# Packing the first sequence's q and k in column halves from two DMA queues, with the layer weights loaded last

### What does this kernel compute?

```python
def _L0_attn_ref(x, Wq, bq, Wk, bk, Wv, bv, Wo, bo):
    B, S, E = x.shape            # 16, 512, 256
    H = N_HEADS                  # 16
    D = E // H
    q = (x @ Wq.T + bq).reshape(B, S, H, D)
    k = (x @ Wk.T + bk).reshape(B, S, H, D)
    v = (x @ Wv.T + bv).reshape(B, S, H, D)
    scores = jnp.einsum('bqnd,bknd->bnqk', q, k) / jnp.sqrt(jnp.float32(D))
    attn = jax.nn.softmax(scores, axis=1)
    out = jnp.einsum('bnqk,bknd->bnqd', attn, v)
    out = out.transpose(0, 2, 1, 3).reshape(B, S, E)
    return out @ Wo.T + bo
...
x = _layernorm(x + _L0_attn_ref(x, ...), axis=-1)
x = _layernorm(x + _L0_ffn_ref(x, ...), axis=-1)     # two layers
```

### Which lines change?

The packs of sequence 0 are cut by columns into a first half (0 to 255) and a rest (256 to 511). SP issues the first half of q for both `ot` in eight DMAs, then that of k for `ot` 0, then the rest of k and the rest of q; ACT issues the first half of k for `ot` 1 after its last part. PE waits for the first halves before unit 0, for the rest of k before unit 2, and for the rest of q before unit 8. ACT waits for each rest before it writes the parts of sequence 1 over them. The load of the next x stands ahead of the packs, and the loads of layer weights and raw weights behind them.

```diff
--- before.py
+++ after.py
@@ -112,6 +112,8 @@
     s_less = sem("less_part")
     s_vv = sem("v_evacuated")
     s_pack = [[sem(f"packed_{n}{i}") for n in "qk"] for i in range(2)]
+    s_first = [sem(f"first_packed_{n}") for n in "qk"]
+    s_rest = [sem(f"rest_packed_{n}") for n in "qk"]
     s_S = sem("scores")
     s_hm = sem("half_max")
     s_nm = sem("negmax")
@@ -179,6 +181,17 @@
     ORDER = part_count_order()
     LESS = [(i, part) for u in range(UNITS) for i, part in less_at_of(READY_AT, u)]
 
+    FIRST, REST = slice(0, SEQ // 2), slice(SEQ // 2, SEQ)
+    PACKED_REST = 16 * len(TERMS)
+    PACKED_FIRST = (PACKED_REST, 2 * PACKED_REST)
+
+    def first_pack(engine, which, ots, cols, signal):
+
+        for t, (of_k, of_q) in enumerate(TERMS):
+            part = of_k if which else of_q
+            engine.dma_start(qk8[0][which][16 * t:16 * t + 16, :, ots, cols], parts[which][:, part, ots, cols]
+                             ).then_inc(signal[which], 16)
+
     def units_of(n):
         return range(UNITS if exists(n) else LAST_LAG + 1)
 
@@ -212,13 +225,18 @@
         sp.wait_ge(s_bo, 5)
         for t in range(3):
             sp.dma_start(b_rows[t:t + 1], b_terms[0:1, t]).then_inc(s_bor, 16)
+        sp.wait_ge(s_pt, CT)
+        load_x(1)
+        sp.wait_ge(s_part, part_count(0, 1, 2))
+        first_pack(sp, 0, slice(0, CT), FIRST, s_first)
+        sp.wait_ge(s_part, part_count(0, 2, 2))
+        first_pack(sp, 1, slice(0, 1), FIRST, s_first)
+        sp.wait_ge(s_part, part_count(0, 3, 2))
+        first_pack(sp, 1, slice(0, CT), REST, s_rest)
+        first_pack(sp, 0, slice(0, CT), REST, s_rest)
         if W0 is not None:
             start_layer_loads(sp, W0, w, 0, s_w0)
             load_raw(sp, raw, w, 0, s_w0)
-        sp.wait_ge(s_pt, CT)
-        load_x(1)
-        for i in range(4):
-            pack(0, 0, i)
 
         def one(n, par, r):
             for u in units_of(n):
@@ -305,6 +323,8 @@
             which, ot = divmod(i, CT)
             if part == 0:
                 act.wait_ge(s_pt, 8 * n + 3 + i)
+                if n == 1:
+                    act.wait_ge(s_rest[which], PACKED_REST)
             else:
                 act.wait_ge(s_less, less_count(n, i, part - 1))
             nc.scalar.activation(parts[which][:, part, ot], B[ot][:], ACT.Identity,
@@ -330,6 +350,8 @@
         evacuate_xT(0)
         for i, part in ORDER:
             part_of_qk(0, i, part)
+        act.wait_ge(s_part, part_count(0, 3, 2))
+        first_pack(act, 1, slice(1, CT), FIRST, s_first)
         act.wait_ge(s_pz, 3)
         for j in range(2):
             evacuate_v(0, 0, j)
@@ -504,8 +526,12 @@
 
             U = UNITS * n + u
             if u == 0 and b == 0:
-                for of in s_pack[par]:
-                    pe.wait_ge(of, PACKED * (r + 1))
+                for of in s_pack[par] if n else []:
+                    pe.wait_ge(of, PACKED * (r + par))
+                for which in range(2) if n == 0 else []:
+                    pe.wait_ge(s_first[which], PACKED_FIRST[which])
+            if n == 0 and b == 0 and u in (TILES // 2, UNITS // 2):
+                pe.wait_ge(s_rest[1 if u == TILES // 2 else 0], PACKED_REST)
             qt, kt = u // TILES, u % TILES
             q8, k8 = qk8[par]
             need(pe, s_exp, 4 * U - 3 + b)
```

### What does the profiler show before the change?

How to read it: one execution, slowest core, us unless ns; L and a number is a source line. 1 busy time by engine, 2 the same in 40 slices (tenths; PEclk the granted TensorE clock), 3 DMA queues, 4 the chain that set the end, 5 groups by cost and what they waited for, 6 DMA issues and landing times.

```text
span 4326.6 us, 95802 instructions
## 1 busy us (share of the span) xinstructions
PE 4105.2 (95%) x36900; PEld 3352.3 (77%) x36960; DVE 3027.5 (70%) x5812; ACT 2963.4 (68%) x7337; POOL 2196.2 (51%) x2168
## 2 busy tenths in 40 slices
PE   5999999999999689999999999999999999999998
PEld 3777777777777468888888888877888888888886
DVE  3999999999999656566666666656666666666664
ACT  3666666666666467777777777767776777677775
POOL 3999999999999523333333333332333333333332
PEclk8999999999999899999999999999999999999999
DMA  6453445344533100000000000000000000000000
GB/s 102 66 77 63 67 66 78 63 63 70 74 62 53 46 28 14 14 16 19 16 14 16 19 16 14 17 32 16 21 19 28 19 24 19 28 19 24 19 24 24
DMA packets 174894, 159.03 MB, mean 37 GB/s; under 512 B 22160, under 2 KB 173416, under 8 KB 174440
## 3 DMA queue, kind: packets, MB, share of 16 engines
q1 hardware_dynamic: 174440, 152.91, 19.1%
HBM read 52.18 MB, written 25.17 MB: 18 GB/s over the span
## 4 chain that ended last, share of the span: by engine, by line
PE 44%; ACT 9%; issue 6%; DVE 3%; POOL 2%; SPq 0%; DMA 0%; POOLq 0%; DVEq 0%; ACTq 0%
PE b_X L1433 10%; PE b_F L1506 7%; PE b_M L1559 5%; PE b_F L1586 5%; PE b_S L1458 4%; PE b_S L1467 4%; PE b_M L1478 4%; ACT L1163 2%; PE b_M L1550 2%; PE b_S L1449 2%; ACT b_g L1163 2%; ACT b_PT L1201 1%; ACT L1169 1%; ACT b_hn L1079 1%; PE b_X L1535 1%
## 5 line engine op out<-in xcount | busy, mean ns | idle before, releaser
L1195 ACT ACTIVATE b_p<-b_S,b_nb,b_rn 128x256 f32<-128x256 f32 (+1 forms) x1024 | 537.2, 534 | 267.6 <-DVE b_nb L1245 264.3
L352 ACT ACTIVATE a_p<-a_S 128x512 f32<-128x512 f32 x1024 | 528.8, 603 | 274.3 <-PE a_S L523 274.3
L399 DVE TENSOR_REDUCE a_half_max<-a_S 128x128 f32<-128x1024 f32 x512 | 603.0, 1219 | 147.9 <-PE a_S L513 142.0
L252 POOL TENSOR_TENSOR a_z<-a_p 128x1024 f32<-128x1024 f32 x256 | 604.6, 2362 | 157.3 <-ACT a_p L352 157.3
L1433 PE MATMUL b_X<-b_wqkv,b_hT 128*128 128x512 f32 x2304 | 647.6, 417 | 1.3 <-DVE b_hT L1269 1.3
L1506 PE MATMUL b_F<-b_hnT,b_w 128*114 128x256 f32 (+1 forms) x4608 | 628.2, 285 | 5.7 <-issue 5.7
L1506 PEld LDWEIGHTS b_F<-b_hnT,b_w 128*114 128x114 f32 (+1 forms) x4608 | 573.0, 177 | 18.6 <-issue 6.1
L973 POOL TENSOR_TENSOR b_t<-b_t 128x512 f32<-128x512 f32 x128 | 164.3, 1284 | 654.5 <-DVE b_t L1219 654.5
L1433 PEld LDWEIGHTS b_X<-b_wqkv,b_hT 128*128 128x128 f32 x2304 | 416.2, 189 | 100.0 <-issue 21.8
L1254 DVE TENSOR_SCALAR b_a<-b_F,w_b 114x256 f32<-114x256 f32 (+1 forms) x384 | 183.7, 478 | 388.1 <-ACT b_g L1106 388.0
L416 DVE TENSOR_TENSOR a_p<-a_p,a_O 128x1536 f32<-128x1536 f32 x256 | 446.0, 1742 | 3.1 <-ACT a_O L326 3.1
(11 more groups left out here) (155 smaller groups left out, 8666.3 us busy)
## 6 DMA issues: line engine op xcount, KB each, us to landing
a_q<-a_parts SPq DMA_DIRECT2D x256, 128.0 KB, 5.0
a_k<-a_parts SPq DMA_DIRECT2D x256, 128.0 KB, 5.0
a_x<-in_x SPq DMA_DIRECT2D x16, 512.0 KB, 4.0
a_xr<-in_x SPq DMA_DIRECT2D x64, 128.0 KB, 5.3
x_after_heads<-a_n SPq DMA_DIRECT2D x64, 128.0 KB, 5.1
b_x<-x_after_heads SPq DMA_DIRECT2D x16, 512.0 KB, 4.7
x_after_layer<-b_xo SPq DMA_DIRECT2D x32, 256.0 KB, 2.3
b_x<-x_after_layer SPq DMA_DIRECT2D x16, 512.0 KB, 4.0
```

The source lines that it names most:

```text
L252: nc.gpsimd.tensor_tensor(z8[:], e[:, 0:8], e[:, 8:16], ALU.add).then_inc(s_zt, 1)
L352: nc.scalar.activation(probs[u % NE][:, hs], S[:, hs], ACT.Exp, scale=HDIM ** -0.5).then_inc(s_exp, 1)
L399: nc.vector.tensor_reduce(out=half_max[:, half], in_=S[:, 8 * half:8 * half + 8].rearrange("p h q -> p q h"), axis=AX.X, op=ALU.max, negat ...
L1195: last = nc.scalar.activation(probs[hf][:, i, keys(w_)], SB[:, i, keys(w_)], ACT.Exp, bias=nb[hf][:, i:i + 1], scale=rn[w_ % 2][:, h:h + 1 ...
```

### What were the times without the change?

| | us |
|---|---|
| median of 3 runs | 4335.45 |
| lowest and highest | 4328.12, 4335.73 |
| the profiled execution | 4329.55 |
| span of its trace | 4326.6 |
| PE busy in the span | 4105.2 (95%) |
| DVE busy | 3027.5 (70%) |
| ACT busy | 2963.4 (68%) |
| POOL busy | 2196.2 (51%) |
| mean granted clock of TensorE | 0.988 |

### What was expected?

PE bounds head attention, but its first scores wait for the packs' bytes. 12 to 17 us less, plus 1 to 2 us for the clock, less some 2 us for smaller packets: about 15, giving 4320 us, range 4309 to 4334.

### Faster or slower?

Run time stayed within half a per cent, down by 0.30%.

The changed kernel takes 4319.64 us (4313.08 to 4321.74), the kernel before, run beside it, 4333.91 us (4326.42 to 4335.73). The ratio is 0.9970, with a 95% interval of 0.9958 to 0.9981: 14.3 us less. The profiled execution took 4320.48 us, its span is 4318.5 us.

The account below looks back on a forecast made before the run.

Parts of the forecast that it names:

- Main cause: Before PE's first scores: the packs' bytes at 127 GB/s set the start; asking for 2.1 of 4.2 MB saves 12 to 17 us.
- the 46 to 51 us forecast: Start of PE's first scores in the changed kernel, 12 to 17 us earlier than 62.88 us.
- its two small terms: Added to the earlier first scores: 1 to 2 us saved by the clock, some 2 us lost to smaller packets.
- The second queue: Before the first scores: later halves, queued on SP from about 40 us, share the engines with ACT's packs; no separate size.
- Packets of half the size: In the packs' transfers: half rows make packets of 512 bytes instead of 1 KB, costing some 2 us.
- strongest counter-case: Packs: a packet costs the same at any size, first scores at 59 us, ACT waits 12 us, 4344 us; slower had 0.09.
- The clock: the step that failed: In the first units: a shorter idle of PE may save the 0.50 clock they ran at, 1 to 2 us.
- When the last part of k is ready: Before the first scores: the last part of k is ready at 36 us (35.50 + 0.69 = 36.2).
- What was put down as harmless: After the first scores: later halves land before they are needed; ACT's issues delay v's evacuation about 6 us, which nothing near needs.
- the 6 us forecast: On ACT: eight pack issues at 0.71 us each delay v's evacuation by about 6 us.

### Why was the prediction right, and where its steps were off?

The prediction was 4320 us, with 4309 to 4334 as its range. 4319.64 was measured, with a ratio of 0.9970 (0.9958 to 0.9981) to the kernel before.

- **Main cause.** PE's first scores wait for packs whose bytes, at a fixed rate, set the start, and the change asks for only half of them. That was the prediction's mechanism, and it held. The first scores moved from 62.88 to 47.69 us, inside the 46 to 51 us forecast. With every transfer of the changed kernel kept and only PE's wait for the later halves put back ahead of the first unit, the first scores came at 62.36 us and the kernel took 4334.27 us, 1.0004 (0.9995 to 1.0013) of before. The halved wait carries the whole gain.
- **How close the number is.** That 4320 lies 0.4 us from the measurement is luck. The prediction started from 4335.45 us, and the kernel before measured 4333.91 beside the changed one; its own terms add up to 11 to 17 us with 14 in the middle, of which it took 15; and its two small terms were off, as said below. The traced pair kept 11.9 of the 15.2 us after the first units and 12.0 at the end of the first stage, and its spans differ by 8.1, while the medians differ by 14.3.
- **The order of the loads.** The prediction gave it no term, and it is idle inside the change: with the weights loaded ahead of the packs again, the first scores came at 47.77 us and the kernel took 4318.07 us (ratio 0.9974, 0.9963 to 0.9985). The likely reason, not tested apart, is that q's first halves of both `ot` are issued together at 24 us, when the last part of q is written and most of the weights are in. In the kernel before, where q's parts for the first `ot` are ready at 20.5 us, the same reordering alone moved the first scores to 57.24 us and the time to 0.9983 (0.9974 to 0.9992). The two gains do not add.
- **The second queue.** The prediction expected the later halves, issued from about 40 us, to share the engines with ACT's packs, and took the queue as it was. They were issued from about 35 us, beside ACT's issues from 32.3 to 37.7 us. The sharing costs 4.4 us of start: with everything on one queue, in the order of need, the first scores came at 43.30 us and the kernel took 4315.22 us (ratio 0.9964, 0.9951 to 0.9976). The rate from the first issue to the first scores was 122 GB/s with one queue and 119 with two. The gain of one queue over two is shown by the start; the intervals of the two ratios overlap. The Trainium skill's page "DMA: Bandwidth & Descriptors", under "Rules for kernel authors", says that spreading DMAs over several issuing engines doesn't raise bandwidth, since all run on the same DMA engines and interleave; by these two rates, the trace agrees.
- **Packets of half the size.** The prediction took 2 us off for them. The rate fell from 127 to about 119 GB/s, which on 2.1 MB is 16.5 against 17.6 us: about 1.1 us. The packet's own share is less sure: with whole rows and only the loads reordered the packs moved 123 GB/s from 28 to 56 us, with half rows 124 from 28 to 47.7 us in the changed kernel, and 118 from 28 to 60 us where PE waited for all of them. Its strongest counter-case, a packet that costs the same at any size, would have halved the rate and is ruled out. The same page of the Trainium skill, under "Why small descriptors are slow (HBM only)", says that transfers from SBUF to SBUF don't suffer from small descriptors; here 512-byte packets ran 4 to 7% slower over the whole of the packs (118 GB/s against 123 and 127), and the measurement decides.
- **The clock: the step that failed.** The prediction added 1 to 2 us for the clock, because PE would idle for a shorter time. The traced execution lost 3.3 us instead: from first scores 15.2 us earlier, the lead was 11.9 us at unit 3. Two steps between units, in windows of 4 us whose granted clock was between 0.60 and 0.97, took 6.9 us each, where the kernel before took 5.3. An execution with the weights first, whose scores began at the same time, had the clock at 1.00 from 60 us on and reached unit 6 3.2 us sooner. The loss doesn't go with the halved wait: with PE waiting for all packs again, and the scores at 62.36 us, the first units still took 1.7 us more than in the kernel before. The shorter idle time, 11.6 us, was still enough for the clock to fall to 0.50 before the scores, so nothing was saved there. Whether no idle time at all would help stays open: with PE filled with matmuls in the wait the kernel took 4320.83 us, but the filling ended 2.4 us before the scores, and the clock fell just as they began. Both the size and the sign of this term were wrong; it stayed small beside the 15.2 us.
- **When the last part of k is ready.** The prediction put it at 36 us, from the trace of before. It was written at 32.30 us in the changed kernel and at 34.23 us in the one with PE filled, whose code is the same up to there: the projections run at half speed (the last block of q's, 3.62 us in the trace of before, took 1.88 us after; this is read from the durations alone, as the profile's granted clock says 1.00 there) until a moment that differs between executions. In the changed kernel the start of the scores follows it nearly one for one (32.30 to 47.69, 34.23 to 49.85). Where PE waits for all packs it does not: with that wait put back the last part was written at 32.48 us, 3.7 us earlier than in the kernel before, and the scores began only 0.5 us earlier. So part of the 15.2 us, up to the 3.9 us by which that part came earlier than in the kernel before, belongs to the execution that was traced and not to the change.
- **What was put down as harmless was so.** No unit waited for the later halves. ACT's eight issues took 5.33 us, near the 6 us forecast, and v's evacuation started at 37.77 us, 5.5 us after the last part of k; with no issues on ACT it started 1.6 us after that part, at 33.66 us. Nothing waited for it.

### What carries over to other kernels?

Where an engine waits for a long queue of transfers, compare their bytes at the measured rate with the gap; if they agree, asking for the needed part first is worth its bytes, and the rest can follow under the work. Then keep one queue in the order of need: here a second one, sharing the same engines, let unneeded bytes ahead and cost 4.4 us of the start. Look too at whether a filling of PE reaches the work that it is meant to warm up for: this one ended 2.4 us short of it. Undo each part of a combined change within it before crediting it, since an edit that helps alone (here the order, 5.6 us of start) can be worth nothing beside the others.

### What did the runs show of the hardware?

- Copies from SBUF to 16 partitions of SBUF ran at 127 GB/s (123 in another run) with packets of 1 KB and at 117 to 119 with 512 bytes, with the engines' share over 1.1. With 512 bytes the rate was uneven, 104 to 147 GB/s in windows of 4 us. The 127 GB/s are 111 GB/s for a full share (127 / 1.14). Loads of x from HBM, also in rows of 1 KB, made 82 GB/s at a share of 0.25 from 72 to 80 us of the kernel before, 328 GB/s for a full share. The packs are slow for what they are, not for a lack of queued work. The cause of the lower rate was not tested.
- Eleven dense matmuls, 9.6 us in all, held the granted clock at 1.00 (2.4 GHz), but only until 2.4 us after the last of them: it was 1.00 from 44 to 48 us, 0.73 from 48 to 52 and 0.50 (1.2 GHz) from 52 to 56, with PE busy for 3.4, 1.9 and 2.3 us of each 4, and the fall came as the first scores began. The Trainium skill's page "TensorE: Matmul & The Clock Gate", in "Part 1: The HAM clock gate", says that activity releases the throttle and that after idle time the clock is low again; the trace agrees.
- The work of the first units raised the clock in all seven traced executions, one of each kernel, and in four of them it fell again before unit 4. The same units took 37.4 to 41.9 us from the first scores to the seventh unit's subtraction of the maximum.
